# Rounding of exp of Q on GpSimd in place of VectorE, in a linear-attention kernel on 8 cores

## The edit

The function `round_q` moves from VectorE's program to GpSimd's, with the same operation on the same tile. In each layer GpSimd runs it for chain 0 ahead of the steps for one over the sum of K of chain 0, and for chain 1 ahead of those of chain 1. VectorE's `phi_q` waits for the same semaphore as before.

```diff
-    def round_q(l, c):          # VectorE
-        if none_at(l):
-            return
-        dve.wait_ge(s.exp_q[c], l + 1)
-        dve.tensor_scalar(m.e[c][:, SEQ:2 * SEQ], m.e[c][:, SEQ:2 * SEQ], 1.0, 1.0, ALU.min,
-                          ALU.subtract).then_inc(s.rounded_q[c], 1)
@@ VectorE's order in a layer
         z_half(l - 1, 1, 1, 1)
-        round_q(l, 0)
         phi_k(l, 0)
         phi_q(l, 0)
@@
         attend(l, 0)
-        round_q(l, 1)
         round_k(l, 1)
         phi_k(l, 1)
         phi_q(l, 1)
@@ GpSimd
+    def round_q(l, c):
+        if none_at(l):
+            return
+        pool.wait_ge(s.exp_q[c], l + 1)
+        pool.tensor_scalar(m.e[c][:, SEQ:2 * SEQ], m.e[c][:, SEQ:2 * SEQ], 1.0, 1.0, ALU.min,
+                          ALU.subtract).then_inc(s.rounded_q[c], 1)
@@ GpSimd's order in a layer
     for l in range(LAYERS):
+        round_q(l, 0)
         over_ksum(l, 0)
+        round_q(l, 1)
         over_ksum(l, 1)
```

## What the kernel has to compute

```python
fmap = lambda t: jax.nn.elu(t) + 1.0
for i in range(8):
    residual = x
    Q = fmap(x @ Wq[i] + bq[i])
    K = fmap(x @ Wk[i] + bk[i])
    value = x @ Wv[i] + bv[i]
    KV = jnp.einsum('nsh,nsh->nh', K, value)
    Ksum = jnp.sum(K, axis=1)
    Z = 1.0 / (Q * Ksum[:, None, :] + 1e-6)
    V = Q * KV[:, None, :] * Z
    attn_out = gelu(V @ Wo[i] + bo[i])
    x = _ln(attn_out + residual, ln1_s[i], ln1_b[i])
    # FFN 128 -> 512 -> 128 with gelu, residual and layer norm follow
```

## The kernel as it stood

| | value |
|---|---|
| median of 3 runs | 189.8 us (189.56 to 190.96) |
| profiled execution, slowest core | span 188.0 us |
| PE busy | 177.1 us, 94% (fillers included: 25.2 us in matmuls with ones) |
| VectorE (DVE) busy | 139.2 us, 74% |
| ScalarE (ACT) busy | 138.8 us, 74% |
| GpSimd (POOL) busy | 54.9 us, 29% |
| granted TensorE clock, mean | 0.994 to 1.000 over the cores |

### One profiled run, no edit

How to read it: one execution, slowest core, us unless ns; L and a number is a source line. 1 busy time by engine, 2 the same in 40 slices (tenths; PEclk the granted TensorE clock), 3 DMA queues, 4 the chain that set the end, 5 groups by cost and what they waited for, 6 DMA issues and landing times.

```text
span 188.0 us, 3849 instructions; the slowest of 8 cores (187.1 to 188.0 us)
## 1 busy us (share of the span) xinstructions
PE 177.1 (94%) x1235; PEld 156.3 (83%) x1235; DVE 139.2 (74%) x562; ACT 138.8 (74%) x282; POOL 54.9 (29%) x128
## 2 busy tenths in 40 slices
PE   7999999999999999999999999999999999999992
PEld 7979798979897989798979897989798979898892
DVE  1597997588758875887588758875887588757783
ACT  2774498499858985898589858985898589856360
POOL 3504233132313232223222322332233223323411
PEclk9999999999999999999999999999999999999999
DMA  6366566664000000000000000000000000000001
GB/s 145 83 179 176 156 171 170 169 174 119 2 3 0 0 3 0 0 0 5 0 0 2 0 3 0 2 0 3 0 3 0 0 2 3 0 0 0 3 0 58
DMA packets 12195, 7.68 MB, mean 41 GB/s; under 512 B 1160, under 2 KB 11024, under 8 KB 12176
## 3 DMA queue, kind: packets, MB, share of 16 engines
q1 hardware_dynamic: 11504, 6.92, 13.6%
q10 hardware_dynamic: 672, 0.52, 1.2%
HBM read 7.18 MB, written 0.26 MB: 40 GB/s over the span
## 4 chain that ended last, share of the span: by engine, by line
PE 38%; DVE 14%; ACT 13%; DMA 13%; SPq 8%; issue 6%; POOL 5%; POOLq 0%; DVEq 0%; ACTq 0%
DMA w<-in_W 11%; PE ps_h L572 10%; PE ps_vo L597 7%; POOL rstd L1514 4%; PE ps_vo L608 3%; ACT L787 3%; PE ps_h L558 3%; PE ps_h L519 3%; PE ps_h L456 2%; SPq L349 2%; DVE y L1133 2%; ACT x_fm L909 2%; DVE vf L1104 2%; DVE phi L1056 2%; PE ps_h L529 2%
## 5 line engine op out<-in xcount | busy, mean ns | idle before, releaser
L787 ACT ACT_TABLE_LOAD x34 | 43.6, 1283 | 2.5 <-issue 1.9
L1514 POOL TENSOR_TENSOR rstd<-mv,minus_half 128x1 f32<-128x1 f32 x48 | 25.7, 548 | 52.4 <-DVE mv L1148 52.4
L884 ACT ACTIVATE h<-ps_h,par 128x256 f32<-128x256 f32 x64 | 26.8, 470 | 7.9 <-PE ps_h L572 3.9
L423 PE MATMUL ps_k<-ones 128*128 128x128 f32 x196 | 25.2, 277 | 0.0
L572 PE MATMUL ps_h<-x_fm,w 128*128 128x256 f32 x96 | 23.4, 380 | 0.0
L423 PEld LDWEIGHTS ps_k<-ones 128*128 128x128 f32 x196 | 23.3, 192 | 0.0
L1155 DVE TENSOR_SCALAR z<-y,mv,rstd 128x128 f32<-128x128 f32 x48 | 16.5, 344 | 4.4 <-POOL rstd L1514 3.0
L572 PEld LDWEIGHTS ps_h<-x_fm,w 128*128 128x128 f32 x96 | 17.0, 191 | 1.6
L597 PE MATMUL ps_vo<-w,h 128*128 128x128 f32 x128 | 17.1, 277 | 0.0
L597 PEld LDWEIGHTS ps_vo<-w,h 128*128 128x128 f32 x128 | 16.0, 195 | 1.3 <-issue 1.1
L1140 DVE BATCH_NORM_STATS2 st<-y 128x6 f32<-128x128 f32 x48 | 14.1, 294 | 0.8
(11 more groups left out here) (165 smaller groups left out, 429.8 us busy)
## 6 DMA issues: line engine op xcount, KB each, us to landing
w<-in_W SPq DMA_DIRECT2D x16, 256.0 KB, 3.3
qkv<-in_Wk SPq DMA_DIRECT2D x8, 64.0 KB, 3.0
qkv<-in_Wq SPq DMA_DIRECT2D x8, 64.0 KB, 2.8
qkv<-in_Wv SPq DMA_DIRECT2D x8, 64.0 KB, 2.8
wo<-in_Wo SPq DMA_DIRECT2D x8, 64.0 KB, 2.6
x_tm<-in_x SPq DMA_DIRECT2D x2, 128.0 KB, 3.8
raw_tern<-in_w_up ACTq DMA_DIRECT2D x1, 256.0 KB, 3.6
raw_tern<-in_w_down ACTq DMA_DIRECT2D x1, 256.0 KB, 5.0
```

The source lines that it names most:

```text
L423: pe.matmul(ps[:, 2 * SEQ * bank:2 * SEQ * bank + P], m.ones[:, 0:P], m.ones[:, 0:P], start=True, stop=True)
L787: act.preload_act_table_set(name)
L884: act.activation(m.h[c][:, k, :], m.ps_h[c][:, k * SEQ:(k + 1) * SEQ], ACT.Gelu_apprx_tanh, bias=m.par[:, col:col + 1]).then_inc(s.gelu_h[ ...
L1514: pool.tensor_tensor(m.rstd[i][c][:, j:j + 1], m.mv[i][c][:, j, 1:2], m.minus_half[:, 0:1], ALU.pow).then_inc((s.rstd1, s.rstd2)[i][c], 1)
```

## A guess before measuring

The prediction took a relay between ScalarE and VectorE to bound the start of a layer. No gain on VectorE plus 0.05 us a layer of latency, 0.4 us, on 189.8 us gave 190.2 us, range 189.1 to 192.6 us.

## Measured

The kernel now needs 2.1% more time.

The changed kernel is slower: the ratio to the kernel before is 1.0214, with a 95% interval from 1.0166 to 1.0262. The median of its four runs is 194.53 us against 189.94 us. One of the four, at 201.16 us, had two cores at a granted clock of 0.902 and is left out of the ratio. The other three took 193.42, 193.52 and 195.53 us; in the longest of them one core had a span of 193.8 us and the others 191.0 to 191.9, and no trace of it shows why. The profiled execution, of the 193.52 us, has a span of 191.8 us against 188.0 us.

The account below looks back on a forecast made before the run.

Parts of the forecast that it names:

- the size of GpSimd's pass: GpSimd's rounding of exp of Q over 256 columns: estimated 0.43 us at best, 0.7 us if reading costs as much again.
- The slack: Before chain 0's phi of Q: a pass is hidden up to 0.55 us; any slip beyond passes on to ScalarE's chain.
- The term taken: Added latency at chain 0's phi of Q: 0.05 us a layer, 0.4 us in all, from 0 to 0.15 us a layer.
- the way to a slower end: GpSimd's pass takes about 0.9 us, chain 0's phi of Q slips 0.35 us in each of eight layers: 192.6 us.
- No gain on VectorE: At a layer's start, the 0.29 us taken from VectorE was spent waiting for ScalarE anyway, in both chains: no gain.
- More slack in chain 1: Chain 1's phi of Q comes behind the rounding and phi of K, which VectorE starts only after 119.63; no size given.
- GpSimd's one over the sum of K: GpSimd's step after phi of K, claimed to start when it did before the change: no cost.

## Afterwards

### Why the prediction was wrong

The cause of the loss: in each of eight layers, VectorE's phi of Q for chain 0 (the last step of the feature map of Q) waits for a rounding pass that takes 1.07 us on GpSimd in place of 0.29 us on VectorE. It starts 0.52 us late for it and hands the delay to ScalarE, whose log of the denominator opens the steps up to the GELU. The period of a layer grew from 18.90 to 19.37 us, and the kernel took 194.53 us against 189.94, outside the range that ended at 192.6. With GpSimd's rounding for chain 0 alone the kernel took 193.83 us against 189.71, the whole loss; for chain 1 alone 190.15 us, a ratio of 1.0044 whose interval holds 1. With chain 0's pass shortened to 0.75 and 0.87 us the period lay 0.12 and 0.26 us above 18.90, against 0.46 at 1.08 us: each time the pass less about 0.62 us.

- The step that failed is the size of GpSimd's pass. It was put at 0.43 to 0.7 us, from a fill of 256 columns (311 ns) and a tensor_scalar of one column (219 ns). (The upper end, with reading at the price of the fill again, is 0.43 + 0.21 = 0.64 us by its own terms, not 0.7.) It took 1.07 us. A pass of 128 columns took 0.75 us and one of 256 columns 1.08 us, so a column costs 2.6 ns where the fill suggested 0.8, and leaving out the second operation saved only 0.21 us. That the fill reads nothing is not the whole reason: an affine select of 128 columns, which reads and writes them, took 292 ns in the kernel before, and the two-operation tensor_scalar of the same shape 0.75 us. Why the latter costs so much more stays open. The Trainium skill, GPSIMD Engine Reference, section 4.1 Engine selection, holds a one-input operation on GpSimd to be roughly at line rate; the trace disagrees for this one, 1075 ns against VectorE's 287 ns.
- The slack was read rightly. The prediction held that a pass up to 0.55 us is hidden and the excess passes on: 1.07 less 0.55 is the 0.52 us by which phi of Q slipped. Eight layers of 0.52 are 4.2 us; 3.8 us arrived in the span, as each layer gives back about 0.05. Slack and give-back together, 0.60 us, are nearly the 0.62 that the three lengths of pass show. The term taken was 0.05 us a layer, where the period grew by 0.47. A pass of 0.9 us, with 192.6 us for the kernel, was named as the way to a slower end: the right mechanism, with a pass that was still too short.
- No gain on VectorE: right. Taking the rounding from VectorE was said to gain nothing, and it did not. VectorE's phi of K waits for ScalarE's rounding of K for chain 0 (it started 0.03 us behind it before and after), and its rounding of K waits for ScalarE's exp for chain 1. In the kernel with GpSimd's rounding for chain 1 alone VectorE idled 0.22 us there.
- More slack in chain 1: right. Its phi of Q slipped by 0.17 us (it started 0.52 us behind the phi of K, 123.46 after 122.94, against 0.35 us before), and ScalarE took its log no later for it: with that chain alone on GpSimd the median period stayed at 18.90 us.
- GpSimd's one over the sum of K was said to start when it did: wrong, though without cost here. It stands behind the pass in GpSimd's order and started 0.47 us after phi of K was done (120.34 after 119.87) in place of 0.10, yet its result was there at 121.22, ahead of its use at 121.56. With the same pass run on GpSimd while VectorE still did the rounding, its output unused, the kernel took 191.39 us against 189.71: there this result came late and moved the period by 0.22 us. How much of that is GpSimd's order and how much its longer pass (1.24 us there, 1.07 in the change) was not separated.

### What to carry to other kernels

What a small pass moved to an idle engine costs is its latency there, not the busy time that it takes from the other: ask which wait ends last at the consumer, and what slack there is in that place, here 0.55 us against a pass of 1.07. A duration for an engine that has no row of the shape is a guess when it comes from other operations: here a fill suggested 0.8 ns a column and the pass took 2.6. A range drawn from such rows should reach several times as far, or the pass be measured by itself first. In an interleaved kernel the same move may be free for one chain and dear for the other, so price each place by itself.

### What the runs showed of the hardware

GpSimd's two-operation tensor_scalar on float32, in place, took 1.07 to 1.08 us for 128x256 (once 1.16) and 0.69 to 0.75 us for 128x128, and with one operation 0.87 us for 128x256. That is a fixed part of about 0.4 us by the difference (0.75 less 128 columns at 2.6 ns), an estimate, more than the 0.22 us that a one-operation tensor_scalar on one column took. In the first layer alone the 128 columns took 0.69 us, and by that a column costs 3.0 ns. Another operation that reads and writes 128 columns was much shorter, in the kernel before:

```profile
L1487 POOL TENSOR_SCALAR_AFFINE_SELECT ident<-ones 128x128 f32<-128x128 f32 x1 | 0.3, 292 | 0.1
```

Where both engines worked in SBUF at once, a VectorE pass was sometimes longer. With the unused pass on GpSimd, VectorE's `vf` pass took 0.57 us where GpSimd's began 0.03 us behind it, against 0.35 us alone. GpSimd's pass took 1.20 to 1.24 us there in all layers but the first, where the in-place one of the change took 1.07; it went from one tile to another, so no run shows whether that or the meeting made it longer. The Trainium skill, GPSIMD Engine Reference, section 8 Key points, says that GpSimd shares its SBUF interfaces with VectorE and contends with VectorE instructions in a 2-port performance mode or with two SBUF inputs; the 0.57 us agree that the two can contend, and no run here shows in which mode `vf` ran. The meeting did not always cost: in the change, GpSimd's pass for chain 1 met VectorE's rounding of K of chain 1, and both kept their 0.29 and 1.07 us; why is open.
